# Moving ScalarE's copy of the weighted sums ahead of a group's first exp, and the first LayerNorm's x_n to GpSimd

### What is the reference?

```python
h = _layernorm(x) * (1 + ca) + sa
# attention, 16 heads of d_k = 8
scores = jnp.einsum('bhqd,bhkd->bhqk', q, k) / math.sqrt(D_K)
attn = jax.nn.softmax(scores, axis=-1)
out = jnp.einsum('bhqk,bhkd->bhqd', attn, v)
x = x + ga * (out @ Wo.T + bo)
h = _layernorm(x) * (1 + cb) + sb
x = x + gb * ffn(h)      # 8 experts, top 2
```

### What was edited?

ScalarE's copy of PSUM to `o_aug`, once per group, was issued behind the first exp of the group's first half step and behind the drain of that half step. It is now issued ahead of that exp. The four ScalarE operations that made `x_n` of batch b + 2 in slots 7 to 10 of batch b are gone; GpSimd makes `x_n` with a multiplication and an addition over all four tiles, between its scatter and the third shift of batch b. Batch 0 keeps ScalarE.

```diff
-            def normalise(n, d, tiles):
...
-                for t in tiles:
-                    ins = act.activation(x_n[:, t, :], rows[:, t, :], ACT.Identity,
-                                         scale=prm_of(n)[:, RSTD + t:RSTD + t + 1], bias=prm_of(n)[:, NMR + t:NMR + t + 1])
-                if tiles[-1] == QT - 1:
-                    ins.then_inc(xn_ready, 1)
+            def normalise_first():
...
@@ slot, ScalarE
                         t, step = 2 * (hh % 2) + half, 2 * k + half
+                        if hh == 0 and half == 0 and 0 <= s - 2 < NS:
+
+                            wait(act, pv_ready, lambda b: NG * b + g - 1, b, d)
+                            if s - 4 >= 0:
+                                wait(act, misc_filled, lambda b: at["o", NG * b + g - 4] + 1, b, d)
+                            act.copy(o_aug[g % 2][:, :], ps[:, PV_BANK, :]).then_inc(pv_taken, 1)
                         if 0 <= s < NS:
...
                             group_drain(other[0], other[1] // NG, other[1] % NG, d)
-                        if hh == 0 and half == 0 and 0 <= s - 2 < NS:
-
-                            wait(act, pv_ready, lambda b: NG * b + g - 1, b, d)
-                            if s - 4 >= 0:
-                                wait(act, misc_filled, lambda b: at["o", NG * b + g - 4] + 1, b, d)
-                            act.copy(o_aug[g % 2][:, :], ps[:, PV_BANK, :]).then_inc(pv_taken, 1)
...
-                    if 7 <= k < 7 + QT and b + 2 < NB:
-                        normalise(b + 2, d, [k - 7])
@@ GpSimd
+            def first_norm(n, d):
+
+                rstd, nmr = (prm_a[:, c0:c0 + QT].unsqueeze(2).to_broadcast([P, QT, D]) for c0 in (RSTD, NMR))
+                wait(pool, xa_loaded, lambda n: 32 * n, n, d)
+                wait(pool, misc_filled, lambda n: at["hT", n - 1] + 1 if n else 0, n, d)
+                pool.tensor_tensor(x_n[:, :, :], x_a[:, :, :], rstd, ALU.mult).then_inc(xn_step, 1)
+                wait(pool, xn_step, lambda n: n, n, d)
+                pool.tensor_tensor(x_n[:, :, :], x_n[:, :, :], nmr, ALU.add).then_inc(xn_ready, 1)
...
                     scatter(b - 3, d, range(3, 2 * QT))
+                if b + 2 < NB:
+                    first_norm(b + 2, d)
                 shift_of(b, 3, d)
```

More of the change, by code:

```diff
@@ L326, in adaln_block @@
         xa_loaded = sem("xa_loaded")
+        xn_step = sem("xn_step")
         xn_ready = sem("xn_ready")
@@ L976, in prm_of @@
                 return prm_a if n else prm[:, 0, :]
-            def normalise(n, d, tiles):
[L980 to L985, removed]
-                for t in tiles:
-                    ins = act.activation(x_n[:, t, :], rows[:, t, :], ACT.Identity,
-                                         scale=prm_of(n)[:, RSTD + t:RSTD + t + 1], bias=prm_of(n)[:, NMR + t:NMR + t + 1])
-                if tiles[-1] == QT - 1:
-                    ins.then_inc(xn_ready, 1)
+            def normalise_first():
+                act.wait_ge(prm_ready, 1)
+                for t in range(QT):
+                    ins = act.activation(x_n[:, t, :], x_all[:, t, :], ACT.Identity,
+                                         scale=prm[:, 0, RSTD + t:RSTD + t + 1], bias=prm[:, 0, NMR + t:NMR + t + 1])
+                ins.then_inc(xn_ready, 1)
             def misc_drain(kind, n, d):
@@ L1055, in batch @@
                     slot(b, k, d)
-            normalise(0, None, range(QT))
+            normalise_first()
             misc_drain("hT", 0, None)
```

### Where does the old version spend its time?

One profiled execution on the slowest core, in us unless ns is written; L12 is line 12 of the kernel. 1 busy time (PEld: TensorE's weight loads), 2 busy tenths in 40 slices (PEclk: granted clock), 3 DMA queues, 4 the chain that ended last, 5 costly groups with the idle time before them and its releaser, 6 DMA issues.

```text
span 1324.0 us, 24514 instructions
## 1 busy us (share of the span) xinstructions
PE 1021.7 (77%) x6746; PEld 470.0 (35%) x6747; DVE 855.7 (65%) x1582; ACT 807.3 (61%) x1356; POOL 667.7 (50%) x999
## 2 busy tenths in 40 slices
PE   3378888888888888888878888887767658888880
PEld 2112223222222222222222222222237557777770
DVE  7377678777877768777786877779614333344445
ACT  2257778777777767777776777777644324444440
POOL 6033151745627365462845637373356566666653
PEclk9669999999999999999999999999999779999985
DMA  7430322424234131332413233140122222254467
GB/s 221 55 60 14 53 49 42 78 56 76 50 58 68 34 72 39 55 65 40 78 31 66 45 61 63 31 73 22 33 74 65 63 70 74 75 138 136 132 188 206
DMA packets 141223, 96.27 MB, mean 73 GB/s; under 512 B 21862, under 2 KB 134611, under 8 KB 141139
## 3 DMA queue, kind: packets, MB, share of 16 engines
q1 hardware_dynamic: 132434, 77.34, 28.9%
q0 software_dynamic: 8704, 17.97, 4.4%
HBM read 40.91 MB, written 28.60 MB: 52 GB/s over the span
## 4 chain that ended last, share of the span: by engine, by line
PE 46%; ACT 12%; issue 11%; POOL 7%; SPq 7%; DVE 6%; another core or an unknown queue 6%; DMA 5%; ACTq 0%; DVEq 0%; POOLq 0%
PE ps L828 13%; ACT probs L1032 8%; PE ps L810 8%; PE ps L876 5%; PE ps L801 5%; PE ps L893 4%; PE ps L885 3%; DVE maxes L1269 3%; DMA q_st<-shift_l 2%; SPq L504 2%; ACT o_aug L1044 2%; PE ps L750 1%; PE ps L730 1%; PE ps L760 1%
## 5 line engine op out<-in xcount | busy, mean ns | idle before, releaser
L1269 DVE TENSOR_REDUCE maxes<-ps 128x2 f32<-128x1024 f32 x512 | 614.7, 1222 | 225.4 <-PE ps L801 200.2
L1032 ACT ACTIVATE probs<-ps 128x1024 f32<-128x1024 f32 x512 | 524.5, 1024 | 189.2 <-PE ps L810 169.0
L828 PE MATMUL ps<-probs,v_aug 128*32 128x512 f32 x2048 | 275.9, 611 | 34.5 <-ACT o_aug L1044 27.5
L810 PE MATMUL ps<-q_st,k_st 64*128 64x512 bf16 x1024 | 201.3, 389 | 115.2 <-ACT probs L1032 96.8
L801 PE MATMUL ps<-k_st,q_st 62*128 62x512 bf16 x1024 | 204.9, 397 | 26.8 <-DMA k_st<-k_parts 17.4
L1481 POOL TENSOR_TENSOR shift_h<-shift_n,one 16x128 bf16<-16x128 f32 x64 | 25.0, 391 | 377.8 <-ACT shift_n L1017 377.1
L1385 DVE COPY probs<-ps 88x256 f32<-88x256 f32 x144 | 60.5, 420 | 167.5 <-PE ps L885 71.6
L1527 POOL DMA_INDIRECT xs_d<-h,rows_o x128 | 125.7, 982 | 36.0 <-issue 36.0
L801 PEld LDWEIGHTS ps<-k_st,q_st 62*128 62x128 bf16 x1024 | 49.5, 93 | 253.0 <-issue 139.3
L810 PEld LDWEIGHTS ps<-q_st,k_st 64*128 64x128 bf16 x1024 | 50.8, 93 | 215.6 <-ACT probs L1032 148.3
L876 PE MATMUL ps<-wg_t,probs 128*128 x288 | 79.6, 361 | 44.1 <-ACT probs L1079 32.6
(11 more groups left out here) (215 smaller groups left out, 1350.6 us busy)
## 6 DMA issues: line engine op xcount, KB each, us to landing
q_st<-q_parts SPq DMA_DIRECT2D x192, 64.0 KB
k_st<-k_parts SPq DMA_DIRECT2D x192, 64.0 KB
probs<-ys_d SPq DMA_DIRECT2D x24, 256.0 KB
q_st<-xs_d SPq DMA_DIRECT2D x72, 65.0 KB
k_st<-xs_d SPq DMA_DIRECT2D x72, 65.0 KB
x_r<-L_attn_x SPq DMA_DIRECT2D x16, 256.0 KB
x_d<-x_s SPq DMA_DIRECT2D x16, 256.0 KB, 2.4
probs<-x_d SPq DMA_DIRECT2D x16, 256.0 KB
```

Of the source, the lines that this page charges most:

```text
L810: mm = pe.matmul(ps[:, 2 * EXP_AREA + side, :], k_st[b % 2][rows, j, P * t:P * (t + 1)], q_st[b % 2][rows, j, :], start=True, stop=True)
L828: mm = pe.matmul(ps[VW * i:VW * (i + 1), PV_BANK, :], v_aug[bp % 2][:, hh, GROUP * gp + i, :], probs[:, gp % 2, i, S * hh:S * (hh + 1)], s ...
L1032: act.activation(probs[:, g % 2, pair_at:pair_at + 2, S * t:S * (t + 1)], ps[:, 2 * EXP_AREA:2 * EXP_AREA + 2, :], ACT.Exp, scale=SCALE).t ...
L1269: dve.tensor_reduce(maxes[g % 2][:, :, hh // 2, tile:tile + 1], ps[:, 2 * area:2 * area + 2, :], AX.X, ALU.max).then_inc(maxes_done, 1)
```

### How fast was the old version?

| what | value |
|---|---|
| time, median of 3 runs | 1336.81 us (1330.16 to 1339.39) |
| time of the profiled execution | 1325.87 us, span 1324.0 us |
| TensorE busy | 1021.7 us (77%) |
| VectorE busy | 855.7 us (65%) |
| ScalarE busy | 807.3 us (61%) |
| GpSimd busy | 667.7 us (50%) |
| exps, `probs` L1032 | 512, 524.5 us |
| reductions, `maxes` L1269 | 512, 614.7 us |

### What did the forecast say?

The attention half step was taken as bound by a loop between TensorE and ScalarE. Saving 14 us at group starts over 16 batches and 2 us from x_n gave 1336.8 - 16 = 1321 us, 8 in 10 between 1306 and 1337.

### Faster or slower?

New time over old: 0.9816, so faster.

| | before | after |
|---|---|---|
| time, median of 10 runs | 1331.1 us (1326.22 to 1339.39) | 1307.62 us (1298.71 to 1315.61) |
| profiled execution, span | 1324.0 us | 1302.5 us |
| ScalarE busy | 807.3 us | 789.3 us |
| GpSimd busy | 667.7 us | 697.1 us |

The kernel became faster: 0.9816 of before, 95% interval 0.9781 to 0.9851, about 24 us where 16 us had been forecast. The forecast of 1321 us counted from 1336.8 us, the median of three runs; in ten runs the median before is 1331.1 us, which is 5.7 of the 13.4 us between forecast and result.

What follows compares the result with a forecast made beforehand.

Steps and rivals of the forecast that it cites:

- the price of a group start: Attention group starts: 0.5 us saved behind q and v, 0.3 behind y, less 4 x 0.1; about 0.9 us per batch.
- the matmuls' wait of 27.5 us: TensorE's weighted-sum matmuls wait for the copy, 27.5 us in all; taken as the bound of the saving.
- The cost in the new place: Gap ahead of a group's first exp: a 0.58 us copy in 0.57 us delays that exp by perhaps 0.1 us.
- The rival: Group's first exp: sums come late, copy costs about 1.0 us in 64 groups; 40 us lost, 1377 us; slower: 0.10.
- a hole for them: GpSimd ahead of the third shift: two operations of about 1.2 us fall into 7.76 us, so nothing there comes later.
- The 2 us counted for them: ScalarE freed of x_n's 4 x 0.48 us per batch, mostly fitting in gaps: 2 us saved over the kernel.

### Why the prediction had the direction right and a size wrong

**The main cause.** In attention four slots of two half steps make a group, and each half step has one exp of ScalarE; a drain is ScalarE's move of a projection (v, y or q) out of PSUM. The kernel became faster because ScalarE's copy of the weighted sums no longer stands behind a drain at the start of a group. That order had two costs in each group: the copy delayed the second exp, and TensorE's next weighted-sum matmuls, which overwrite the bank that the copy reads, waited for it and held up the score matmuls queued behind them. With the copy's move alone the kernel took 0.9815 of before (0.9776 to 0.9853), the same as the full change (0.9816); with x_n moved to GpSimd alone it took 1.0012 (0.9983 to 1.0041).

**The step that failed: the price of a group start.** The prediction counted per batch 0.5 us behind q and v, 0.3 us behind y and nothing in the group without a drain, less 0.1 us four times, 0.9 us in all. Measured from the starts of the exps, the four group starts gained 0.82 us (q), 0.49 us (v), 0.86 us (y) and 0.18 us (no drain), 2.35 us in all. In batches 1 and 2, which scatter no rows and whose group starts agree to 0.01 us, it is 2.85 us: 1.36 us at the second exp of the groups, close to the 1.3 us counted there before anything was taken off, and 1.49 us at the third exp, for which nothing was counted. So what was left out is the second of the two costs. The prediction saw the matmuls' wait of 27.5 us and used it only as a bound, as if it were the same time as the exp's delay. The rows of the kernel before show that it comes on top:

```profile
625.27 1.04 ACT L1032 ACTIVATE probs<-ps 128x1024 f32<-128x1024 f32 x1
625.44 1.06 PE L828 MATMUL ps<-probs,v_aug 128*32 128x512 f32 x8 [0.79 <-ACT o_aug L1044]
626.64 0.39 PE L801 MATMUL ps<-k_st,q_st 62*128 62x512 bf16 x2
...
627.29 1.02 ACT L1032 ACTIVATE probs<-ps 128x1024 f32<-128x1024 f32 x1 [0.20 <-PE ps L810]
```

The weighted-sum matmuls begin 0.17 us after the second exp and take 1.06 us, so the score matmuls for the third exp come late and it begins 2.02 us after the second. After the change the same matmuls begin 0.23 us ahead of the second exp, and the third follows after 1.62 us: 0.40 us. The second exp itself comes 1.72 us after the first instead of 2.18: 0.46 us. The two add up. The test that parts them put the copy behind the exp but ahead of the drain: ScalarE still does drain and copy in one gap, yet the kernel took 0.9827 (0.9773 to 0.9881), and TensorE's wait for the copy fell from 27.5 to 2.2 us. So most of the gain, 0.66 of 0.82 us at a start with q and 2.13 of 2.85 us over the four starts of batches 1 and 2, is had by getting the copy out from behind the drain; the gap ahead of the first exp adds the rest.

**The cost in the new place was counted too high.** The prediction took 0.1 us per group for the copy in the gap ahead of the first exp. The half steps that end in that exp are 1.60 us before and after in slot 11, and 1.58 and 1.59 in slot 15. The sums are finished as the exp before ends, and the copy's 0.58 us are over when the score matmuls are. The rival, that the copy waits there for its sums and costs about 1.0 us per group, did not come: ScalarE's copy waited for TensorE 3.4 us in the whole kernel.

**x_n.** That its operations on ScalarE stood in gaps, and that GpSimd had a hole for them, held. The 2 us counted for them could not be seen.

**What was not foreseen: part of the gain is not seen at the end.** The group starts gained 2.35 us per batch, the whole batch 1.37 us. In the two traces the second half of slot 3 grew from 2.24 to 2.54 us, and the end of slot 6 with slot 7 from 6.79 to 7.44 us.

In slot 3 TensorE's score matmuls are late, and the exp follows them within 0.1 us. They wait for the transfer of the next group's shift (`q_st<-shift_l`): 8.4 us in all before the change and 11.4 us after it. With seven eighths of the transfers that stack q and k left out, this wait was nothing in the kernel before and 0.7 us in the changed one, and that half step took 1.59 and 1.65 us.

In slots 6 and 7 ScalarE or VectorE stands still though the matmuls it waits for are done, and this goes with GpSimd's scatters. Moved to behind slot 9 in the changed kernel, they left 4.65 of the 7.44 us, slot 11 became longer instead, and the kernel took 0.9634 of before (0.958 to 0.9688). In batches 0 to 2, which scatter nothing, it is 4.6 us before and after.

How much of the gain the change itself lost in these places stays open, as each figure is from one traced execution. With the stacks cut, the two kernels differed in slots 6 and 7 by 0.28 us and not 0.65. And the kernel with x_n alone moved, no faster than the one before on the same chip, had 2.72 and 7.39 us in the two places of its trace, where the trace of the kernel before has 2.24 and 6.79: they differ that much between two traces even where nothing was gained. So it is not shown that the change makes them longer.

**What holds the engines up in slots 6 and 7 is not settled.** For the longest of these waits (3.57 us before one exp) the trace names no matmul, drain or copy as what ended it; it puts it down to "remote". The Trainium skill, "Runtime: NRT & Kernel Launch", section "Instruction fetch mechanics", says that each engine's sequencer fetches its instructions ahead over a DMA queue of its own, in blocks of 256. The Trainium skill, "DMA: Bandwidth & Descriptors", section "Issuing engines are not separate DMA queues", says that transfers started by different engines run interleaved on the same 16 DMA engines. By these two, scatters could hold back the instructions of ScalarE and VectorE. The trace of the changed kernel does not bear this out: the profile has instruction queues (q14, 52 packets, and q8, 32 packets), but from 404 to 450 us, around that wait, it lists packets of the two data queues alone. No run tried it.

### What carries over to other kernels?

When an operation releases a bank for a second engine, count both what it delays on its own engine and what the second engine's late start delays behind it; here 0.46 us and 0.40 us at one group start, and a total wait of 27.5 us in the profile was no upper bound for the gain (33 us at the group starts of 14 batches). Put such a release ahead of a drain that itself waits for a matmul, and best into the gap in which the loop waits anyway. Compare the two traces step by step by the starts of the loop's own instruction: that shows what the moved instruction is worth where nothing disturbs it, and where other waits take part of it back.

### What did the runs show of the hardware that was not expected?

A stand of ScalarE can cost twice: here TensorE's clock fell behind it. Windows of the kernel before (start and end, us, then busy us of PE, PEld, DVE, ACT and POOL with their counts, granted clock of TensorE, DMA share, GB/s); an exp had waited 1.99 us until 607.02:

```profile
605.00:609.00 4.00, 2.03 (x13) 0.52 (x6) 3.02 (x6) 1.82 (x4) 0.95 (x1) 1.00 0.10 33
609.00:613.00 4.00, 3.62 (x15) 0.48 (x13) 1.51 (x3) 2.82 (x4) 0.00 (x0) 0.57 0.00 0
613.00:617.00 4.00, 3.72 (x27) 1.33 (x27) 3.40 (x8) 3.26 (x7) 1.27 (x3) 1.00 0.01 2
```

TensorE was busy for only 2.03 of 4 us, and in the next 4 us the granted clock was 0.57 on average, that is at 1.2 GHz for most of them; the weighted-sum matmuls in it took 1.94 us where they take 1.06 at 2.4 GHz. Slot 8 begins there, and from its first exp to its third it took 5.22 us; in batches 1 and 2, where no stand precedes it and the granted clock was 1.00, it took 4.32 us.

GpSimd's five indirect stores that scatter rows take about 1.0 us each of GpSimd's own time, and yet their place counts for the whole kernel: with them behind slot 9, so that x_n, the third shift and a division come ahead of them, the changed kernel took 0.963 of before, where it had taken 0.982.

A transfer can be late because of others in flight: one of the shift's, of 4 KB, was issued at 817.09 us with the stacks in flight, and the matmuls that waited for it began at 821.30 us.
